# Sliding-window attention on one core: probabilities turned before the next scores, 0/1 masks, the query norm applied in the row minimum

**Profile.** How to read it: one execution, slowest core, us unless ns; L and a number is a source line. 1 busy time by engine, 2 the same in 40 slices (tenths; PEclk the granted TensorE clock), 3 DMA queues, 4 the chain that set the end, 5 groups by cost and what they waited for, 6 DMA issues and landing times.

```text
span 135.8 us, 3400 instructions
## 1 busy us (share of the span) xinstructions
PE 103.5 (76%) x1262; PEld 84.4 (62%) x1262; DVE 83.4 (61%) x281; ACT 97.2 (72%) x259; POOL 81.3 (60%) x102
## 2 busy tenths in 40 slices
PE   0088899996099369987958597979797979797962
PEld 0087788984099269964847375756565656565730
DVE  0549987909999947125759632666666666666431
ACT  0449367999999999999999746647676767676310
POOL 8257878999959988998300846624444444444400
PEclk9999999999959955999999955599999999999999
DMA  2967699996610721100000000000020002000211
GB/s 59 317 208 255 157 249 270 415 418 256 196 34 31 217 56 48 51 0 0 0 0 5 0 5 0 0 7 2 5 77 0 5 0 82 0 5 2 77 43 39
DMA packets 5632, 12.19 MB, mean 90 GB/s; under 512 B 1694, under 2 KB 4126, under 8 KB 4638
## 3 DMA queue, kind: packets, MB, share of 16 engines
q0 software_dynamic: 1376, 6.44, 14.5%
q1 hardware_dynamic: 3760, 4.87, 11.3%
q10 hardware_dynamic: 480, 0.66, 1.4%
HBM read 12.87 MB, written 2.62 MB: 114 GB/s over the span
## 4 chain that ended last, share of the span: by engine, by line
PE 35%; ACT 31%; DVE 16%; DMA 7%; issue 6%; ACTq 2%; POOL 1%; POOLq 0%
PE PB L954 7%; DMA C<-in_shape_const 7%; DVE kg L667 7%; DVE xboth L679 6%; ACT mask L748 6%; PE PB L840 5%; ACT vT L291 5%; ACT mabs L746 5%; PE PB L983 5%; PE PB L989 5%; ACT v2t L281 3%; PE PB L999 3%; PE PB L934 3%; ACT kT L291 3%; PE PB L968 2%
## 5 line engine op out<-in xcount | busy, mean ns | idle before, releaser
L459 POOL TENSOR_TENSOR xboth<-xboth,rden 128x352 f32<-128x352 f32 x32 | 24.1, 773 | 34.5 <-DVE rden L672 34.5
L667 DVE CUSTOM_DVE_ANT_0 kg<-PB,mask 128x176 f32<-128x176 f32 x64 | 18.0, 337 | 19.6 <-PE PB L954 19.5
L796 ACT ACTIVATE xboth<-kg,low 128x176 f32<-128x176 f32 x64 | 27.4, 433 | 0.0
L804 ACT COPY xboth<-PB 128x256 f32<-128x256 f32 x16 | 6.0, 372 | 18.8 <-PE PB L964 18.8
L983 PEld LDWEIGHTS PB<-xboth,vg 128*32 128x32 f32 x256 | 4.6, 115 | 14.3 <-DVE xboth L679 13.7
L983 PE MATMUL PB<-xboth,vg 128*32 128x64 f32 x256 | 7.3, 236 | 7.9 <-DVE xboth L679 7.9
L954 PE MATMUL PB<-kT,qT 32*64 32x176 f32 (+2 forms) x384 | 11.1, 299 | 1.9 <-ACT kT L291 1.4
L968 PE MATMUL PB<-C,xboth 128*128 128x128 f32 x64 | 12.5, 291 | 0.0
L886 PE MATMUL PB<-vTt,kT 128*96 128x128 f32 x64 | 9.1, 312 | 4.4 <-DVE vTt L606 4.4
L679 DVE COPY xboth<-PB 128x512 f32<-128x512 f32 x16 | 10.7, 669 | 2.7 <-PE PB L968 2.7
L796 ACT ACTIVATION_READ_ACCUMULATOR xboth<-kg,low 128x1 f32 x64 | 12.2, 190 | 0.0
(11 more groups left out here) (181 smaller groups left out, 268.5 us busy)
## 6 DMA issues: line engine op xcount, KB each, us to landing
xn<-in_x SPq DMA_DIRECT2D x2, 512.0 KB, 5.9
scratch_v<-vg SPq DMA_DIRECT2D x1, 768.0 KB, 4.3
scratch_k<-kg SPq DMA_DIRECT2D x1, 768.0 KB, 4.3
out<-xn SPq DMA_DIRECT2D x3, 256.0 KB, 2.3
wT<-in_w_qkvT SPq DMA_DIRECT2D x1, 512.0 KB
C<-in_shape_const ACTq DMA_DIRECT2D x1, 504.0 KB, 9.4
woT<-in_w_oT SPq DMA_DIRECT2D x1, 256.0 KB
out<-xn SPq DMA_DIRECT2D x2, 128.0 KB, 2.3
```

The lines of the kernel that those rows point to most:

```text
L459: nc.gpsimd.tensor_tensor(pr, pr, rden[:, n, 2 * j:2 * j + 2].unsqueeze(2).broadcast_to([P, 2, NPOS]), ALU.mult).then_inc(normed, 1)
L667: v.tensor_tensor_reduce(masked[:, n % 3, g, :], PB[:, g, 0:NPOS], mask[:, n, P * (g % 2):P * (g % 2) + NPOS], 1.0, 3e38, ALU.add, ALU.min ...
L796: a.activation(prob[:, n % 3, g // 2, SECOND * (g % 2):SECOND * (g % 2) + NPOS], masked[:, n % 3, g, :], ACT.Exp, scale=-1.0, bias=low[:, ...
```

**Starting point.**

| | before |
|---|---|
| time, median of 3 runs | 137.77 us (137.68 to 137.87) |
| the profiled execution's own time | 137.57 us |
| its span in the profile | 135.8 us |
| busy: PE / DVE / ACT / POOL | 103.5 / 83.4 / 97.2 / 81.3 us |
| first scores begin on PE | 70.68 us |
| last pair's row minimum on DVE ends | about 124 us |
| ScalarE's mask instructions (L746, L748) | 8.5 + 8.8 us busy, 16 each |
| VectorE's last query operation (L638) ends | 54.8 us |

**Task.**

```python
q = _rms(einsum('btd,od->bto', x, Wq) by head, q_norm_scale); k the same with Wk; v = x @ Wv.T
pos = kv_lens[:, None] + arange(T)
q, k = _rope(q, pos), _rope(k, pos)
k_blocks = k_blocks.at[blk, :, off, :].set(k); v_blocks = v_blocks.at[blk, :, off, :].set(v)   # blk from the table; later sequences win
scores = einsum('bghtd,bgsd->bghts', qg, k_all) * SCALE
allowed = (kpos <= pos) & (kpos > pos - WINDOW)
p = softmax(where(allowed, scores, -inf)); o = einsum('bghts,bgsd->bghtd', p, v_all)
x = x + einsum('bto,do->btd', o, Wo)
x = x + (L1_weights[subject] applied to x over its 32 tokens + bias[subject])
```

**Change tried.** In the loop, TensorE turns the probabilities of pair n-2 before it issues the scores of pair n, and VectorE copies them before it takes the row minimum. The masks become 0/1 comparisons: GpSimd makes the last 48 columns of each, VectorE the first 128 (twice, for the wrapped order), two pairs before the loop and one in each round; ScalarE makes none. The queries stay unnormalised and carry a factor 2^-80; their norm, laid out by a small product on TensorE (`norm`), is the per-row scale of the row minimum. The rotations of keys and queries and the multiplication by `keep` move from GpSimd to VectorE, the latter inside the merges, which become 16 instructions for keys and 16 for values. The rebuild products select by two halves of the rows instead of a widened one-hot tile. Some bank copies move from ScalarE to VectorE, the copies of values are written in another order, and the store of the rebuilt keys, the loads of the table and some small operations are split or moved.

```diff
-        turns = [(kind, 2, q) for kind in "vk" for q in range(4)] + [("tail", 0, q) for q in range(8)]
+        turns = [("v", 2, q) for q in range(4)] + [("k", 2, q) for q in range(4)]
+        turns += [("tail", 0, q) for q in range(8)]
         turns += [("v", tile, q) for tile in range(2) for q in range(4)]
-        turns += [("q", q // 2, q % 2) for q in range(4)]
+        turns += [("q", q % 2, q // 2) for q in range(4)]
         mains = [("main", 0, q) for q in range(8)]
         keys = [("k", tile, q) for tile in range(2) for q in range(4)]
-        turns += keys[:4] + mains[:4] + keys[4:]
+        turns += keys[:4] + mains[:4] + keys[4:7] + [("norm", 0, 0)] + keys[7:]
+        norms = turns.index(("norm", 0, 0))
         early = len(turns)
         turns += mains[4:]
         bank_of = [u % 8 for u in range(early)] + [4, 5, 6, 7]
-        dve_kinds = {"q": (0, 2), "k": (0, 2), "main": (0, 2, 4, 6)}
-        by_dve = [u >= 8 and (i + 2 * tile if kind == "q" else i % 4) in dve_kinds.get(kind, ()) for u, (kind, tile, i) in enumerate(turns)]
+        dve_kinds = {"q": (0, 1, 2, 3), "k": (0, 2), "main": (0, 2, 4, 6), "v": (1, 3), "norm": (0,)}
+        by_dve = [u >= 8 and (2 * i + tile if kind == "q" else i) in dve_kinds.get(kind, ()) for u, (kind, tile, i) in enumerate(turns)]
...
+            if kind == "norm":
+                return copy(rqS[:, :, :].rearrange("p n g -> p (n g)"), bank[:, 0:NPAIR * G])
...
+            if kind == "v":
+                return copy(dst.rearrange("p b (j o) -> p b j o", o=BLOCK)[:, :, :, 4 * q:4 * q + 4], src.rearrange("p o j b -> p b j o"))
...
+            for n in range(NPAIR):
+                nc.gpsimd.tensor_scalar(mask[:, n, P:NPOS], C[:, COLS["rpos"][0] + P:COLS["rpos"][1]], upper[:, n:n + 1], None,
+                                        ALU.is_gt).then_inc(tail_mask_ready, 1)
...
+            link(v.tensor_tensor(wboth[:, :], wpart[:, 0, :], wpart[:, 1, :], ALU.add))
+            link(v.tensor_tensor(wlast[:, :], wboth[:, 0::2], wboth[:, 1::2], ALU.add))
+
+            link(v.scalar_tensor_tensor(vidw[:, :], vidw[:, :], 7.0, wlast[:, :], ALU.add, ALU.mult))
+            link(v.tensor_scalar(vidw[:, :], vidw[:, :], -7.0, None, ALU.add))
+            v.tensor_tensor(seq[:, :, :], idrow[:, :].unsqueeze(1).broadcast_to([P, NTILE, NENT]),
+                            vidw[:, :].unsqueeze(2).broadcast_to([P, NTILE, NENT]), ALU.is_equal).then_inc(sel_ready, 1)
...
+                for o in range(4 * k, 4 * k + 4):
+                    rows = dst[0:NENT, 2, P * o:P * o + P]
+                    n = o // 2
+                    ins = v.scalar_tensor_tensor(rows, rows, keep[:, o:o + 1], PB[0:NENT, 4 + n // 4 + 2 * (o % 2), P * (n % 4):P * (n % 4) + P],
+                                                 ALU.mult, ALU.add)
+                ins.then_inc(merged, 1)
...
+            swapped(ks4, k4, ropeB[:, 1], [P, NTILE, G, 16])
+            link(straight(ka4, k4, ropeA[:, 1], [P, NTILE, G, HD]))
             dve.wait_ge(ksq_ready, 1)
             v.reduce_sum(ssk[:, :, :], ksq.rearrange("p (n g d) -> p n g d", n=NTILE, g=G), AX.X).then_inc(kss_ready, 1)
-
-            dve.wait_ge(kept, 1)
+            link(v.tensor_tensor(ka, ka, ksw, ALU.add))
+            dve.wait_ge(krms_ready, 1)
+            link(v.reciprocal(rk[:, :, :], rk[:, :, :]))
+            for k in range(4):
+                n = slice(2 * k, 2 * k + 2)
+                v.tensor_tensor(k4[:, n], ka4[:, n], rk[:, n, :].unsqueeze(3).broadcast_to([P, 2, G, HD]), ALU.mult).then_inc(k_roped, 1)
...
+            for n in halves:
+                q4 = qs[:, n, :].rearrange("p n (h d) -> p n h d", h=H)
+                link(swapped(qsw[:, n, :].rearrange("p n (h d) -> p n h d", h=H), q4, ropeB[:, 0, n], [P, NTILE // 2, H, 16]))
+                link(straight(q4, q4, ropeA[:, 0, n], [P, NTILE // 2, H, HD]))
+                v.tensor_tensor(qs[:, n, :], qs[:, n, :], qsw[:, n, :], ALU.add).then_inc(q_roped, 1)
...
+            def spread_norms():
+
+                dve.wait_ge(qrms_ready, 1)
+                link(v.reciprocal(rq[:, :, :], rq[:, :, :]))
+                for i in range(2):
+                    for pair in range(2):
+                        col = COLS["b4"][0] + 2 * pair + i
+                        v.tensor_scalar(rqx[:, i, :, :, pair, :], rq[:, :, :].rearrange("p m (h g) -> p h m g", h=GSZ), C[:, col:col + 1],
+                                        1.0 / UNIT, ALU.mult, ALU.mult).then_inc(rqx_ready, 1)
...
+            def main_mask(n):
+
+                for start in (0, NPOS):
+                    ins = v.tensor_scalar(mask[:, n, start:start + P], cst("rpos")[:, 0:P], lower[:, n:n + 1], None, ALU.is_lt)
+                ins.then_inc(main_mask_ready, 1)
+
+            main_mask(0)
+            main_mask(1)
...
-                    v.tensor_tensor_reduce(masked[:, n % 3, g, :], PB[:, g, 0:NPOS], mask[:, n, P * (g % 2):P * (g % 2) + NPOS], 1.0, 3e38,
+                    v.tensor_tensor_reduce(masked[:, n % 3, g, :], PB[:, g, 0:NPOS], mask[:, n, P * (g % 2):P * (g % 2) + NPOS],
+                                           rqS[:, n, g:g + 1], 3e38,
...
             for n in range(NPAIR + 4):
+                if 2 <= n < NPAIR + 2:
+                    probs_main(n - 2)
+                if 1 <= n <= NPAIR:
+                    denominators(n - 1)
                 if n < NPAIR:
                     row_min(n)
+                if n + 2 < NPAIR:
+                    main_mask(n + 2)
                 if n == 0:
                     take_turned(range(early, len(turns)))
-                if 1 <= n <= NPAIR:
-                    denominators(n - 1)
-                if 2 <= n < NPAIR + 2:
-                    probs_main(n - 2)
+                    pick_biases()
                 if n >= 4:
                     (second_residual if n % 2 else first_residual)(n // 2 - 2)
...
-            def attention_mask(n):
-
-                if n >= 2:
-                    act.wait_ge(mask_ready, n - 1)
-                a.activation(mabs[:, n % 2, :], cst("rpos"), ACT.Abs, bias=mid[:, n:n + 1]).then_inc(mabs_ready, 1)
-                act.wait_ge(mabs_ready, n + 1)
-                a.activation(mask[:, n, :], mabs[:, n % 2, :], ACT.Relu, bias=half_[:, n:n + 1]).then_inc(mask_ready, 1)
...
+                for n in range(4 * half, 4 * half + 4):
                     for o in range(2):
-                        at = P * (2 * (n % 2) + o)
-                        ins = t.matmul(PB[0:NENT, 4 + k, at:at + P], sel[:, n, o, :], kv[:, n, cols], start=True, stop=True)
+                        at, rows = P * (n % 4), slice(64 * o, 64 * o + 64)
+                        ins = t.matmul(PB[0:NENT, 4 + n // 4 + 2 * o, at:at + P], seq[rows, n, :], kv[rows, n, cols],
+                                       start=True, stop=True, tile_position=(64 * o, 0))
                 ins.then_inc(comp_done, 1)
 
...
+                elif kind == "norm":
+                    pe.wait_ge(rqx_ready, 4)
+                    for i in range(2):
+                        for h in range(GSZ):
+                            at = HD * (2 * i + h)
+                            ins = t.matmul(bank[at:at + T, 0:NPAIR * G], cst("tsel"), rqx[:, i, h].rearrange("p m b g -> p (m b g)"),
+                                           start=True, stop=True, tile_position=(0, at))
...
             for n in range(NPAIR + 4):
+                if n == 2:
+                    for u in range(early, len(turns)):
+                        pe.wait_ge(*took(u))
+                if 2 <= n < NPAIR + 2:
+                    turn_probs(n - 2)
                 if n < NPAIR:
                     scores(n)
                 if n == 0:
                     for u in range(early, len(turns)):
                         turn(u)
-                if n == 2:
-                    for u in range(early, len(turns)):
-                        pe.wait_ge(*took(u))
-                if 2 <= n < NPAIR + 2:
-                    turn_probs(n - 2)
                 if n >= 4:
                     (second_layer if n % 2 else project)(n // 2 - 2)
```

More of the change, by code:

```diff
@@ L50 @@
 NOPATCH = 100000.0
-FAR = 2.0 ** 100
+UNIT = 2.0 ** -80
 TWO_PI = 2.0 * np.pi
@@ L75, in shape_constants @@
         "second": o2[:, None],
-        "t127": (t + WINDOW - 1)[:, None],
-        "t129": (t + WINDOW + 1)[:, None],
+        "t1": (t + 1)[:, None],
+        "t128": (t + WINDOW)[:, None],
+        "tsel": (t[:, None] == np.arange(T)),
         "slot": np.stack([4 * k + quad - BACK for k in range(NROW)], 1),
@@ L91, in shape_constants @@
         "diag": (quad[:, None] == quad[None, :]),
-        "rpos": FAR * np.tile(np.arange(WRAP) % NPOS, (P, 1)),
+        "rpos": np.tile(np.arange(NPOS), (P, 1)),
     }
@@ L148, in build @@
         mask = sb("mask", [P, NPAIR, WRAP])
-        mabs = sb("mabs", [P, 2, WRAP])
+        rqx = sb("rqx", [P, 2, GSZ, NTILE, 2, G])
+        rqS = sb("rqS", [P, NPAIR, G])
         mtmp = kT[:, :, :].rearrange("p b n -> p (b n)")
@@ L299, in _ @@
```

(140 more changed lines are left out.)

57 lines of the change are left out of this document (17 added, 40 removed).

**After the run.** Run time went down by 8.3%.

| | before | after |
|---|---|---|
| time, median of 10 runs each, taken together | 137.88 us | 126.77 us (125.48 to 127.61) |
| ratio | | 0.9172, 95% interval 0.9139 to 0.9205 |
| the profiled execution's own time | 137.57 us | 127.56 us |
| its span in the profile | 135.8 us | 125.7 us |
| first turned bank taken on ScalarE | 45.78 us | 38.44 us |

The kernel is 8.3% faster. Two further executions of the changed kernel, the profiled one and one of 128.76 us, are not among its ten. In the two profiles the stage ahead of the first scores gave 5.6 us and the loop 4.5 us, together the 10.1 us between the spans.

The account below looks back on a forecast made before the run. The prediction took the stage before the first scores (70.7 us) and the loop of 16 pairs to bound the kernel. 137.8 - 6 (loop) - 6 (first stage) = 125.8 us, predicted as 126 us, range 120.5 to 131.5.

Parts of the forecast that it names:

- the ring of copy, weighing, scores and row minimum: Loop: copy of turned probabilities, weighing, next scores, row minimum, next copy close in 3.33 us; turning and copying first opens it.
- TensorE's own work: Loop: without TensorE's mean wait of 0.53 us for the copy, 2.8 us of the 3.33 us round is left.
- the ring through GpSimd: Loop: turning, copy (0.59), reciprocal, GpSimd's product (1.50) and turning again come close as a second limit, about 2.8 us.
- 2.95 us a round: Loop: round length taken after the change, saving about 0.38 us over 16 rounds, 6 us.
- The masks on VectorE, which the prediction feared: Loop: VectorE gains two mask instructions each round; in the slower case they hold the round at 3.3 us.
- the forecast of 6 us: Stage before the loop: first scores, at 70.7 us before, were taken to come 6 us earlier.
- ScalarE's queue sets when the turning begins: Before the loop: ScalarE's masks end at 45.9 us; taking 17.3 us off lets turning begin some 8 us earlier.
- What VectorE gives back: Before the loop: rotations, 32 small merges, norm layout and four value copies (about 0.9 us) load VectorE; turned copies end near 64-65 us.
- The strongest way to slower: Both stretches: in-order VectorE becomes the limit, queries ending no earlier than 54.8 us, some 8 us of copies and masks behind.
- The 141 us: Whole kernel: time named if VectorE limits both stretches; slower by over 0.2% was given chance 0.07.

**Why the prediction was right, and which of its steps failed.**

The main cause of the 11.1 us has two parts, each shown from both sides. In the loop the probabilities are turned and copied ahead of the next scores and row minimum: that order alone, in the kernel before, took the time from 138.1 to 131.8 us, and the old order put back into the changed kernel took it from 126.8 to 135.2 us. In the first stage ScalarE no longer makes masks while the rotations and the multiplication by `keep` have left GpSimd: the masks left out took the kernel before from 138.1 to 134.3 us, and ScalarE's mask instructions put back alone took the changed kernel from 126.8 to 132.2 us.

**The loop: the mechanism held, the saving on a round was mis-sized.** The prediction said that the ring of copy, weighing, scores and row minimum (3.33 us) opens, put both TensorE's own work and the ring through GpSimd at about 2.8 us, and took 2.95 us a round, 0.38 us over 16 rounds, 6 us. The ring did open; the steady round is 3.07 us, so 0.26 us are saved. It is set as forecast by two things close together, TensorE's own work and the ring through GpSimd's 1.5 us product: with most of half that product left out (in the kernel before with the new order) two rounds fell from 6.15 to 5.94 us, and the chain then lay on TensorE, so that its own work is 2.97 us a round, not 2.8. The masks on VectorE, which the prediction feared, do not lengthen the steady round: with the new order alone it is also 3.07 us, while VectorE is busy 16.6 of 24 us instead of 23.3.

The loop is 4.5 us shorter all the same, in the profiles. From the first scores to VectorE's first copy of the probabilities it takes 7.41 us instead of 6.71. Of the fifteen intervals between these copies, the first three shrank from 13.30 to 9.44 us, the next nine from 29.94 to 27.56, and the last three grew from 8.11 to 9.14, since a round without new scores was short in the old order. The first three hang on TensorE's clock too. Rows of the view by stretches, first of the kernel before, then of the kernel before with the new order alone (length, busy us of PE, PEld, DVE, ACT and POOL with their instructions, granted clock, DMA share, GB/s):

```profile
79.00:88.00 9.00, 8.21 (x108) 5.92 (x104) 4.11 (x21) 4.77 (x21) 4.85 (x7) 0.50 0.01 2
```

```profile
78.00:81.00 3.00, 3.00 (x46) 2.07 (x48) 1.25 (x7) 1.91 (x9) 1.83 (x4) 0.50 0.02 5
82.00:90.00 8.00, 7.78 (x145) 5.18 (x144) 5.18 (x27) 6.29 (x27) 4.78 (x7) 1.00 0.01 3
```

Before, the clock was granted at 0.50 (1.2 of 2.4 GHz) from 79 to 88 us, and rounds took 4.20 to 4.68 us. With the old order put back into the changed kernel it was at 0.50 from 73 to 82 us, with two rounds of 4.4 us. With the new order alone it was at 0.50 only from 78 to 81 us, with TensorE busy all the while, and full from 82 us on; the first three intervals took 9.59 us, although the first scores came as late as before (71.1 us). In all five traces with the new order these three take 9.4 to 9.9 us, in all three with the old order 12.6 to 13.3. So these 3.7 us belong to the new order, which shortens the low stretch in the rounds, and not to an earlier start of the loop; why the clock rises sooner is open. In the changed kernel the clock was at 0.50 from 63 to 69 us, over the first scores and the last turned banks, whose 16 transposes took 3.51 us instead of 1.90, and full from 70 us on. The prediction had taken all rounds at the steady length.

**The first stage: the forecast of 6 us came out (5.6), in part by luck, since a step failed.** The step was that ScalarE's queue sets when the turning begins, so that taking 17.3 us of masks off it lets the turning begin some 8 us earlier, the merged values being there at 32.8 us. They were there, but TensorE takes its work in order, and ahead of the first transpose (L921) stand the rebuild products of the keys (L886), which wait for the key rotation. In the kernel before that rotation waited for GpSimd and ended at 39.4 us. Rows of its timeline, of VectorE and of TensorE:

```profile
30.30 2.48 DVE L583 TENSOR_TENSOR vg<-PB,vg 96x512 f32<-96x512 f32 x4 [3.21 <-POOL vg L374]
...
37.10 5.40 PE L886 MATMUL PB<-vTt,kT 128*96 128x128 f32 x32 [4.41 <-DVE vTt L606]
42.34 1.49 PE L921 MATMUL PB<-C,vg 96*128 96x96 f32 x16
```

The transposes began at 42.3 us, so a free ScalarE could have taken the first bank at about 42.8 instead of 45.8 us: 3 us earlier, not 8. With the masks left out in the kernel before, the one traced execution, the longest of four, shows 1.6 us at the first bank and 1.3 at the first scores. The time fell by 3.7 us over all four and by 4.6 by the two shorter ones; where those gained is not recorded.

The change removed this second limit too: its transposes begin at 37.8 us, and only so did the first bank come 7.3 us earlier, at 38.4 us. The prediction had counted the moves from GpSimd to VectorE only as a load. Alone they buy next to nothing: with ScalarE's mask instructions put back into the changed kernel the first scores are at 70.2 us, those of before at 70.7, and the time is 132.2 us, against 131.8 us for the new order of the loop alone. In that kernel the first bank is even taken 3.5 us later than in the kernel before, so the copies behind it have become shorter. ScalarE copies a bank of values in 0.51 us where it took 0.91, with the values written in another order, and VectorE takes half of them at 0.62 us each, where the prediction had 0.9. No run isolates what these copies are worth.

**What VectorE gives back was sized well.** The prediction had its turned copies end near 64 to 65 us; the last ended at 64.1 us. The strongest way to slower, VectorE as the limit of both stretches, came true for the first stage, where the chain runs over it from 22 to 62 us, but the first scores came 5.6 us earlier; in the loop it did not. The 141 us named for that way were not added up from its terms.

**What to carry to other kernels.**

Where two engines of a loop wait for each other in order, look first at what closes the ring, and issue the consumer of older data ahead of the producer of new data. Before a queue is called the limit, follow what its first free instruction would then wait for: here a second chain ended 3 us ahead of the first in the profile of before, so that relieving the queue alone could not start the turning 8 us earlier, and shortening the second chain alone gave next to nothing. A busy share of 97%, as VectorE has in the changed loop, is no limit by itself: with the new order alone the same round of 3.07 us has VectorE at 69%.

**What the runs showed of the hardware.**

An instruction on VectorE that meets one on GpSimd can be held until that one has ended. Two rows of the kernel before, from the timeline:

```profile
32.70 3.61 POOL L374 TENSOR_TENSOR kg<-kg,keep 96x2048 f32<-96x2048 f32 x1
...
33.34 3.26 DVE L605 TENSOR_TENSOR qsw<-qsw 128x256 f32<-128x256 f32 x1
...
36.97 0.42 DVE L605 TENSOR_TENSOR qsw<-qsw 128x256 f32<-128x256 f32 x1
```

The same sum of two SBUF tiles takes 0.42 us when that multiplication is over, and 3.26 us when it starts inside GpSimd's multiplication, ending 0.3 us behind it. So part of the second limit of the first stage was this wait, and moving `keep` off GpSimd removed it. The masks on VectorE show it again, in the changed kernel:

```profile
67.55 0.47 DVE L638 TENSOR_SCALAR mask<-C,lower 128x128 f32<-128x128 f32 x2
...
73.34 1.51 POOL L433 TENSOR_TENSOR xboth<-xboth,rden 128x352 f32<-128x352 f32 x2 [0.85 <-DVE rden L659]
...
74.44 1.17 DVE L638 TENSOR_SCALAR mask<-C,lower 128x128 f32<-128x128 f32 x2
74.80 0.73 POOL L424 TENSOR_TENSOR wbd<-wsel,C 128x256 f32<-128x256 f32 x1
```

Two masks take 0.47 us while GpSimd is idle, and 1.17 us beside GpSimd's products. The Trainium skill, "SBUF — State Buffer", section "Who interferes with whom", says that VectorE and GpSimd share a pair of ports, held by one instruction for its whole length, and that a VectorE instruction with two SBUF inputs contends for it with a GpSimd instruction that reads SBUF, as one in a two-port mode does. The rows agree: the sum of two SBUF tiles ended behind GpSimd's multiplication, and the masks, which read one SBUF tile, took 0.70 us longer beside the products; that they ran in a two-port mode is not shown.

The row minimum with a scale per row instead of the constant 1.0 takes 394 ns by the median instead of 336, four times a round; with the old order of the loop put back into the changed kernel the round is 3.57 us instead of 3.33, and with the new order it is 3.07 us with either.
